# The first norm of a four-layer model taken apart: input rows in quarters, modulation in two parts, first projections inside the norm

### What is the reference?

```python
mod = (_silu(L0_c) @ L0_wmod).reshape(L0_c.shape[0], 6, 1, -1)
sa, ca, ga, sb, cb, gb = (mod[:, 0], mod[:, 1], mod[:, 2], mod[:, 3], mod[:, 4], mod[:, 5])
ga = (2 * (ga >= 0) - 1) * jnp.maximum(jnp.abs(ga), 0.25)
gb = (2 * (gb >= 0) - 1) * jnp.maximum(jnp.abs(gb), 0.25)
h = _layernorm(x, axis=-1) * (1 + ca) + sa
x = x + ga * _L0_attn_ref(h, ...)   # 64 heads of 64, 8 key/value heads, window of 128, sinks
...
```

### Which lines change?

- The rows are copied in four parts. The modulation weights are copied in two parts, between the first and the second and between the second and the third of these; the constants come behind the rows. The weights of the first attention come in two parts, its output weights last.
- The modulation is packed anew (`c` of all four layers first) and put elsewhere in SBUF, so that one instruction of ScalarE and one of VectorE take the place of four each. Its products go to banks 4 to 7, and its gates are made in two parts, layer 0 first.
- The root of the variances is taken in two halves of 16 tiles, and the buffers of the first norm lie at the end of the working tile.
- `entry_pe`, `entry_dve` and `entry_act` replace the norm's functions at this place. They put the masks, the biases and the four first projections of the attention between the tiles of the norm; TensorE, VectorE and ScalarE each meet them at a fixed place in their own order. The attention then begins with its scores.
- GpSimd's preparation for the attention no longer waits for the end of the norm.

The projection code that moved into functions of its own is unchanged. The semaphores that the parts of the rows and weights borrow count to 32 at their later use.

```diff
          ("same32", 128), ("sel32", 128), ("lev", 8 * 128), ("split", 4)]
-MODS = [(f"{n}{l}", w) for l in range(4) for n, w in (("c", 16), ("w", 768))]
-L0A = [("wq", 4096), ("wo", 4096), ("wk", 1024), ("wv", 512), ("bq", 32), ("bk", 8),
-       ("bv", 512), ("bo", 1), ("sink", 64)]
+MODS = [(f"{n}{l}", w) for n, w in (("c", 16), ("w", 768)) for l in range(4)]
+L0A = [("wk", 1024), ("wv", 512), ("bq", 32), ("bk", 8), ("bv", 512), ("bo", 1), ("sink", 64),
+       ("wq", 4096), ("wo", 4096)]
 L0F = [("gk", 16), ("gb", 16), ("w1", 1024), ("w3", 1024), ("w2", 2048), ("sw1", 128),
...
     m = K()
-    m.M = views(k.T, MODS)
     r = Region(k.T, TW)
-    r.at = width(MODS)
+    r.at = 3076
+    m.tile = r.get(width(MODS))
+    m.M = views(m.tile, MODS)
+    m.c = m.tile[:, 0:64]
     m.e1, m.e2, m.sT, m.a, m.b = r.get(64), r.get(64), r.get(64), r.get(128), r.get(128)
     return m
...
 def modulation_out_act(k, e, ls):
     for l in ls:
         e.wait_ge(*k.s_mmm(l + 1))
-        k.ca.then(e.activation(k.modT[:, 96 * l:96 * l + 96], k.bank[l][:, 0:96], ACT.Copy, bias=0.0, scale=1.0))
+        k.ca.then(e.activation(k.modT[:, 96 * l:96 * l + 96], k.bank[4 + l][:, 0:96], ACT.Copy, bias=0.0, scale=1.0))
 
 
 def modulation_act(k, m, e):
     e.wait_ge(k.dsem["mods"], 16)
-    for l in range(4):
-        done(e.activation(m.e1[:, 16 * l:16 * l + 16], m.M[f"c{l}"], ACT.Exp, bias=0.0, scale=-1.0), k.s_mexp, l == 3)
+    e.activation(m.e1, m.c, ACT.Exp, bias=0.0, scale=-1.0).then_inc(k.s_mexp.sem, 1)
 
 
 def modulation_pe(k, m, e):
-    e.wait_ge(k.dsem["const"], 16)
+    e.wait_ge(k.dsem["mods"], 16)
     e.wait_ge(*k.s_msT(1))
     for l in range(4):
+        if l == 1:
+            e.wait_ge(k.dsem["out"], 16)
         for j in range(6):
-            done(e.matmul(k.bank[l][:, 16 * j:16 * j + 16], m.M[f"w{l}"][:, 128 * j:128 * j + 128],
+            done(e.matmul(k.bank[4 + l][:, 16 * j:16 * j + 16], m.M[f"w{l}"][:, 128 * j:128 * j + 128],
                           m.sT[:, 16 * l:16 * l + 16], start=True, stop=True), k.s_mmm, j == 5)
 
...
-
-
-def modulation_last_dve(k, m, e):
+    e.tensor_tensor(m.sT, m.c, m.e2, ALU.mult).then_inc(k.s_msT.sem, 1)
+
+
+def modulation_last_dve(k, m, e, l0, l1):
     c = k.cd
-    e.wait_ge(k.dsem["const"], 16)
-
-    e.wait_ge(k.ca.sem, 4)
-    v = k.modT[:, :].rearrange("p (l h j b) -> p (l h) j b", h=2, j=3, l=4)
+
+    e.wait_ge(k.ca.sem, l1)
+    v = k.modT[:, 96 * l0:96 * l1].rearrange("p (l h j b) -> p (l h) j b", h=2, j=3, b=16)
     g = v[:, :, 2, :]
-    a, b = (x.rearrange("p (l b) -> p l b", l=8) for x in (m.a, m.b))
+    a, b = (x[:, 32 * l0:32 * l1].rearrange("p (l b) -> p l b", b=16) for x in (m.a, m.b))
     c.hold(e)
...
 
+def entry_pe(k, n, a, e):
+    for i in range(NT):
+        c, j = divmod(i, 4)
+        e.wait_ge(*k.s_xn(i + 1))
+        if i == 0:
+            e.wait_ge(k.dsem["const"], 16)
+        past(e, k.s_h, 2 * (c - 3))
+        transpose(k, e, k.bank[c % 4][:, 128 * j:128 * j + 128], n.xn[i % 8]).then_inc(k.s_turned.sem, 1)
+        if i == 15:
+            e.wait_ge(*k.s_h(2))
+            e.wait_ge(*a.t_w)
+            attention_project_pe(k, a, e, "q0", 0)
+        elif i in (19, 25):
+            attention_project_pe(k, a, e, "k" if i == 19 else "v", 0)
+    attention_project_pe(k, a, e, "q1", 0)
+
+
+def entry_dve(k, m, n, a, e):
+    half = [slice(0, 16), slice(16, 32)]
+
+    def variance(h):
+        e.wait_ge(*k.s_aggr(16 * h + 16))
+        e.tensor_scalar(n.v1[:, half[h]], n.var[:, half[h]], 1e-5, None, ALU.add).then_inc(k.s_var.sem, 1)
+
+    def root(h):
+        e.wait_ge(*k.s_std(h + 1))
+        k.cd.then(e.reciprocal(n.rstd[:, half[h]], n.v1[:, half[h]]))
+
+    def normalise(first, last):
+        for i in range(first, last):
+            past(e, k.s_turned, i - 7)
+            e.tensor_scalar(n.xn[i % 8], k.X[:, i * 128:(i + 1) * 128], n.mean[:, i:i + 1], n.rstd[:, i:i + 1],
+                            ALU.subtract, ALU.mult).then_inc(k.s_xn.sem, 1)
+
+    e.wait_ge(k.dsem["x"], 16)
+    for i in range(8):
+        stats(k, e, i)
+    modulation_dve(k, m, e)
+    e.wait_ge(k.dsem["eb"], 16)
+    for i in range(8, 16):
+        stats(k, e, i)
+    variance(0)
+    e.wait_ge(k.dsem["l2f"], 16)
+    for i in range(16, 24):
+        stats(k, e, i)
+    modulation_last_dve(k, m, e, 0, 1)
+    root(0)
+    e.wait_ge(k.dsem["l3f"], 16)
+    for i in range(24, NT):
+        stats(k, e, i)
+    variance(1)
+    k.cd.hold(e)
+    normalise(0, 8)
+    root(1)
+    attention_masks_dve(k, a, e)
+    k.cd.hold(e)
+    normalise(8, 16)
+    modulation_last_dve(k, m, e, 1, 4)
+    normalise(16, 26)
+    attention_biases_dve(k, a, e)
+    attention_project_dve(k, a, e, "k", 0)
+    normalise(26, 30)
+    attention_project_dve(k, a, e, "v", 0)
+    normalise(30, NT)
+
+
+def entry_act(k, m, n, a, e):
+    modulation_act(k, m, e)
+    modulation_out_act(k, e, (0,))
+    for h in range(2):
+        if h == 1:
+            modulation_out_act(k, e, (1, 2))
+        v = n.v1[:, 16 * h:16 * h + 16]
+        e.wait_ge(*k.s_var(h + 1))
+        e.activation(v, v, ACT.Sqrt, bias=0.0, scale=1.0).then_inc(k.s_std.sem, 1)
+    modulation_out_act(k, e, (3,))
+    e.wait_ge(*k.s_mod(1))
+    for b in range(NB):
+        c = b // 2
+        e.wait_ge(*k.s_turned(4 * c + 4))
+        e.activation(k.HT[:, b * 256:(b + 1) * 256], k.bank[c % 4][:, (b % 2) * 256:(b % 2) * 256 + 256], ACT.Identity,
+                     scale=k.modT[:, n.s_c + 16 + b:n.s_c + 17 + b],
+                     bias=k.modT[:, n.s_c + b:n.s_c + b + 1]).then_inc(k.s_h.sem, 1)
+        if b == 8:
+            e.wait_ge(*a.t_w)
+            attention_project_act(k, a, e, 0)
+
+
...
 
 def attention_plan(k, l, no, w, t_w):
     a = K()
-    a.l, a.w, a.t_w, a.no = l, w, t_w, no
+    a.l, a.w, a.no = l, w, no
+    a.t_w, a.t_o = t_w
     a.nG, a.HG, a.d, a.CH = 8, 8, 64, 4
...
         piece(i, 2, high, (1,), "values", last=True)
         piece(j, 0, low, (1,), "values", last=True)
 
-    for step in ("q0", "k", "v", "q1"):
-        project(step, 0)
+    e.wait_ge(*k.s_h(16))
     e.wait_ge(*s["part"](5))
+    e.wait_ge(*a.t_o)
     for n, turning, leaving, ahead, kv in attention_rounds(a):
         if n is not None:
             scores(2 * n)
...
-def attention_dve(k, a, e):
-    s, w, c_ = a.s, a.w, k.cd
-    e.wait_ge(*k.s_h(16 * a.no + 16))
-    e.wait_ge(*a.t_w)
-    c_.then(e.tensor_scalar(a.nsink, w["sink"], -1.0, None, ALU.mult))
-
+def attention_masks_dve(k, a, e):
+    s = a.s
+    e.wait_ge(k.dsem["const"], 16)
     e.scalar_tensor_tensor(out=a.isold, in0=k.C["ident"], scalar=-NEG, in1=k.C["mwin"][:, 0:128], op0=ALU.mult,
                            op1=ALU.add).then_inc(s["part"].sem, 1)
     e.tensor_tensor(a.isnew, k.C["ident"], k.C["tri"], ALU.add).then_inc(s["part"].sem, 1)
+
+
+def attention_biases_dve(k, a, e):
+    s, w, c_ = a.s, a.w, k.cd
+    e.wait_ge(*a.t_w)
+    c_.then(e.tensor_scalar(a.nsink, w["sink"], -1.0, None, ALU.mult))
     for r in range(2):
         rows = slice(64 * r, 64 * r + 64)
         e.tensor_copy(a.bk[rows, :], w["bk"].rearrange("p (m r) -> p r m", r=2)[rows, r]).then_inc(s["part"].sem, 1)
     c_.hold(e)
     e.wait_ge(*s["part"](4))
-    e.wait_ge(*s["zero"](4))
+
...
         e.tensor_tensor(x, x, a.acc[:, 0:256], ALU.add).then_inc(s["x"].sem, 1)
         e.wait_ge(*s["x"](b + 1))
 
+    e.wait_ge(*k.s_h(14))
     e.memset(a.Sb[2][:, :], 0.0).then_inc(s["part"].sem, 1)
-    project("k", 0)
-    project("v", 0)
+    e.wait_ge(*s["zero"](4))
     for n, turning, leaving, ahead, kv in attention_rounds(a):
         if n is not None:
             project("q1", n)
...
 
 def attention_pool(k, a, e):
     s, c_ = a.s, k.cq
-    e.wait_ge(*k.s_h(16 * a.no + 16))
-    e.wait_ge(*a.t_w)
     for pt in a.PT:
         e.memset(pt[:, 512:1536], 0.0).then_inc(s["zero"].sem, 1)
     for x in range(2):
         e.wait_ge(*s["zero"](2 + x))
+        e.wait_ge(k.dsem["const"], 16)
         e.tensor_copy(a.turnedmask[64 * x:64 * x + 64, :],
                       k.C["mwin"][64 - 64 * x:128 - 64 * x, 128:256]).then_inc(s["zero"].sem, 1)
     e.wait_ge(*s["zero"](4))
         e.tensor_tensor(tk.rearrange("p (t h) -> p t h", t=2), ng.rearrange("p (t h) -> p t h", t=2),
                         a.w["sink"][:, q0:q0 + 4].unsqueeze(1).broadcast_to([P, 2, 4]), ALU.add).then_inc(s["sshift"].sem, 1)
 
+    e.wait_ge(*a.t_w)
     both(0)
     sinks(0)
     for i in range(a.units):
...
-        d = {n: (s, 16) for n, s in k.dsem.items()}
+        d = {n: (s, 32 if n in ("eb", "l1f", "l2f", "l3f", "out") else 16) for n, s in k.dsem.items()}
         sm = views(k.W3, SM)
         mod = modulation_plan(k)
         r = lambda: Region(k.T, TW)
         ln = [None] * 8
-        ln[0] = layernorm_plan(k, 0, 0, 0, r(), 0)
-        a0 = attention_plan(k, 0, 0, views(k.W1, L0A), d["l0a"])
+        ln[0] = layernorm_plan(k, 0, 0, 0, Region(k.T[:, TW - 1024:TW], 1024), 0)
```

(137 more changed lines are left out.)

### What did one profiled run look like?

The page is one execution under the profiler, slowest core; times in us unless marked ns, Lnnn a source line. Parts: engine busy times, 40 slices in busy tenths (PEclk is TensorE's granted clock), DMA queues, the critical chain, the costliest instruction groups (busy, mean ns, idle before and its releaser), DMA issues.

```text
span 3855.2 us, 93891 instructions
## 1 busy us (share of the span) xinstructions
PE 3537.3 (92%) x32902; PEld 2466.6 (64%) x32902; DVE 3046.5 (79%) x11273; ACT 2232.6 (58%) x6991; POOL 1449.0 (38%) x1750
## 2 busy tenths in 40 slices
PE   7999999999999989899989978989987999899965
PEld 5888888888888866666644433335555666555543
DVE  6888888888888866667769976777885787778781
ACT  5988988988888842257754433433433222367621
POOL 2455555554554510135538856530100000222217
PEclk8999999999999989969999989999997999889967
DMA  3000000000000012210000000000000000000023
GB/s 130 3 3 3 3 3 3 3 3 3 3 3 3 3 53 85 71 67 2 2 1 1 0 12 0 1 1 1 1 1 34 1 1 1 1 34 2 2 83 49
DMA packets 30898, 64.59 MB, mean 17 GB/s; under 512 B 3424, under 2 KB 19808, under 8 KB 29152
## 3 DMA queue, kind: packets, MB, share of 16 engines
q1 hardware_dynamic: 24288, 52.29, 3.9%
q0 software_dynamic: 6144, 6.30, 1.0%
HBM read 49.93 MB, written 8.65 MB: 15 GB/s over the span
## 4 chain that ended last, share of the span: by engine, by line
PE 70%; DVE 17%; ACT 5%; issue 5%; POOL 2%; DMA 1%; DVEq 0%; POOLq 0%; ACTq 0%; SPq 0%
PE ps L176 9%; PE ps L536 8%; PE ps L496 7%; PE ps L473 6%; PE ps L520 6%; PE ps L1679 3%; PE ps L1650 3%; PE ps L1648 3%; PE ps L2354 3%; PE ps L2341 2%; DVE gbbc L2393 2%; PE ps L1019 2%; DVE gbbc L2382 2%; PE ps L997 2%; DVE gbbc L2388 2%
## 5 line engine op out<-in xcount | busy, mean ns | idle before, releaser
L741 ACT ACTIVATE T<-T 128x128 f32<-128x128 f32 x1024 | 397.0, 398 | 8.5 <-DVE T L662 8.5
L741 ACT ACTIVATE W<-T 128x128 f32<-128x128 f32 x1024 | 397.1, 399 | 3.7 <-DVE T L662 3.7
L642 DVE CUSTOM_DVE_ANT_0 T<-ps,C 128x128 f32<-128x128 f32 x1536 | 380.6, 285 | 0.0
L652 DVE COPY_PREDICATED W<-gbbc,ps 128x512 f32<-128x512 int32 x512 | 342.7, 722 | 3.1 <-PE ps L176 2.6
L536 PE MATMUL ps<-W,gbbc 64*64 64x128 f32 (+1 forms) x6912 | 316.4, 310 | 2.1 <-DVE W L652 1.2
L496 PE MATMUL ps<-T 64*64 64x192 f32 (+2 forms) x8192 | 313.9, 290 | 4.1 <-DVE T L642 4.1
L176 PE MATMUL ps<-C,T 128*128 128x128 f32 (+1 forms) x1620 | 263.8, 300 | 49.7 <-DVE T L307 18.8
L1246 POOL TENSOR_TENSOR QK<-T,QK 128x512 fp32r<-128x512 f32 x128 | 162.3, 1277 | 385.8 <-ACT T L1206 263.0
L496 PEld LDWEIGHTS ps<-T 64*64 64x64 f32 x8192 | 255.0, 133 | 78.3 <-issue 45.4
L536 PEld LDWEIGHTS ps<-W,gbbc 64*64 64x64 f32 x6912 | 279.8, 132 | 25.0 <-PE ps L536 18.9
L832 POOL TENSOR_TENSOR W<-W,T 128x512 f32<-128x512 f32 x256 | 261.0, 1041 | 77.8 <-DVE T L669 77.8
(11 more groups left out here) (427 smaller groups left out, 8811.6 us busy)
## 6 DMA issues: line engine op xcount, KB each, us to landing
T<-crow_dram SPq DMA_DIRECT2D x128, 128.0 KB, 3.0
W<-in_l1f_dram SPq DMA_DIRECT2D x1, 6152.0 KB, 18.0
W<-in_l0a_dram SPq DMA_DIRECT2D x1, 5172.5 KB, 25.6
W<-in_l2f_dram SPq DMA_DIRECT2D x1, 3160.0 KB, 10.3
W<-in_l3f_dram SPq DMA_DIRECT2D x1, 3076.0 KB, 9.8
W<-in_sm_dram SPq DMA_DIRECT2D x1, 2729.0 KB, 9.1
W<-in_l0f_dram SPq DMA_DIRECT2D x1, 2256.0 KB, 30.4
X<-in_x_dram SPq DMA_DIRECT2D x1, 2048.0 KB, 7.7
```

The lines of the kernel that those rows point to most:

```text
L642: done(e.tensor_tensor_reduce(sm[:, at:at + 128], src, m, 1.0, -3.0e38, ALU.add, ALU.max, mx[:, col:col + 1]), s["masked"], x == (3 if ban ...
L652: e.copy_predicated(a.PT[t % 2][:, 512 + 512 * j:1024 + 512 * j].rearrange("p (h w) -> p h w", h=4), is_.unsqueeze(1).broadcast_to([P, 4, ...
L741: done(e.activation(a.Pr[i % 4][:, at:at + w_], a.Sm[i % 2][:, at:at + w_], ACT.Exp, bias=a.ngs[i % 4][:, c:c + 1], scale=a.scale, accum_o ...
```

### How fast was the old version?

| | before |
|---|---|
| time, median of 3 runs | 3850.78 us (3842.77 to 3852.43) |
| time of the profiled execution | 3856.91 us |
| its span | 3855.2 us, mean granted clock 0.944 |
| PE busy | 3537.3 us (92%) |
| DVE busy | 3046.5 us (79%) |
| ACT busy | 2232.6 us (58%) |
| POOL busy | 1449.0 us (38%) |
| the chain that ended last | PE 70%, DVE 17%, ACT 5%, issue 5% |

### What happened to the run time?

New time over old: 0.9976, so close to no change.

The change took 3843.14 us (median of 20 runs) against 3850.85 us (20 runs) of the kernel before. The medians are 7.7 us apart. The ratio over the runs is 0.9976, 95% interval 0.9966 to 0.9985: 0.24% faster, some 9 us. The profiled execution took 3849.24 us.

What follows compares the result with a forecast made beforehand. TensorE was taken to bound the unchanged attention behind the first 44 us; first scores moving from 44.1 to 35.7 us gain 8.4 us, plus about 1 us at full clock, giving 3841 us, 8 times in 10 between 3833 and 3849 us.

Steps and rivals of the forecast that it cites:

- The statistics start near 5 us: Entry, first norm: with a quarter of the rows the statistics start near 5 us, instead of waiting for all until 8.55 us.
- The modulation's products leave the chain, near 9 to 20 us: Entry, TensorE: the modulation's products, 10.44 us on the chain, leave it; only layer 0's share must precede the norm's output.
- VectorE carries about 13 us from the first tile of the norm to the last: First norm: VectorE carries masks, biases, remaining gates and two projections between its tiles of 0.26 us, about 13 us in all.
- TensorE waits some 2 us for the copy of the query: First norm, twentieth tile: TensorE meets the key projection and waits some 2 us for ScalarE's copy of the query.
- The first scores come at about 35.7 us, a gain of 8.4 us: Start of the attention: last tile normalised at about 34 us, first scores at about 35.7 us against 44.1, gaining 8.4 us.
- About 1 us more if TensorE enters the attention at full clock: Start of the attention: about 1 us more gain comes if TensorE enters it at full clock.
- A start without half clock would give 3836 us: Way to a clear gain: the attention starts without the half clock, at about 3836 us; chance of faster 0.41.
- The other side: half clock for 40 us longer, 3862 us: Interrupted transposes leave TensorE at clock 0.50 for 40 us longer, losing 20 us against 8.4, 3862 us; chance of slower 0.05.

### Why was the prediction right, and which of its terms was too small?

The prediction was 3841 us, 0.25% below, between 3833 and 3849 us, just inside the bound of no change. Measured: 3843.14 us, 0.24% below, interval 0.15 to 0.34%.

**The main cause.** The change moves the first scores from 44.0 to 33.9 us, and from there the kernel runs as before. Before, TensorE's modulation waited until 14.98 us for the constants and ended at 25.4 us, the norm's output, which waited for all of it, at 36.3 us, and the four projections followed one after the other to 44.1 us. Now the modulation starts at 8.94 us and is off the chain, the statistics start with the first quarter of the rows at 4.59 us, and the projections run between the tiles. Two executions of each kernel, by the lines of the scores' products and of the attention's output scaling (min/median/max ns, first to last start). The kernel before, first and second trace:

```profile
L496 PE MATMUL ps<-T x8192: 216/322/579, 44.0 to 1359.9; 64*64 64x192 f32 x99, 64*64 64x128 f32 x52, 64*64 64x64 f32 x49
L712 DVE TENSOR_SCALAR gbbc<-ps,W,modT x16: 532/534/543, 149.6 to 1378.7; 128x256 f32<-128x256 f32 x16
```

```profile
L496 PE MATMUL ps<-T x8192: 216/322/579, 44.0 to 1353.8; 64*64 64x192 f32 x99, 64*64 64x128 f32 x52, 64*64 64x64 f32 x49
L712 DVE TENSOR_SCALAR gbbc<-ps,W,modT x16: 534/535/544, 143.5 to 1372.6; 128x256 f32<-128x256 f32 x16
```

The change, first and second trace:

```profile
L586 PE MATMUL ps<-T x8192: 216/322/374, 33.9 to 1342.8; 64*64 64x192 f32 x99, 64*64 64x128 f32 x52, 64*64 64x64 f32 x49
L813 DVE TENSOR_SCALAR gbbc<-ps,W,modT x16: 534/535/544, 132.8 to 1361.7; 128x256 f32<-128x256 f32 x16
```

```profile
L586 PE MATMUL ps<-T x8192: 216/322/524, 33.5 to 1345.5; 64*64 64x192 f32 x99, 64*64 64x64 f32 x53, 64*64 64x128 f32 x48
L813 DVE TENSOR_SCALAR gbbc<-ps,W,modT x16: 534/535/543, 135.7 to 1364.4; 128x256 f32<-128x256 f32 x16
```

From the first scores to the last output scaling these are 1334.7, 1328.6, 1327.8 and 1330.9 us. Six more traces, of kernels with one part of the change undone, with added products, or with everything behind the first attention left out, lie between 1328.0 and 1330.7 us. Only the first trace of the kernel before, on which the prediction had to rest, stands out, by about 6 us, for its long half clock (23.9 us, the second trace 6.8 us). With everything behind the first attention left out, the kernel took 1387.31 us before and 1378.02 us after: 9.3 us, which is the 0.24% of the full kernel.

**What the parts are worth.** With the four projections alone put back behind the norm, the first scores came at 40.6 us, 6.7 us later; with the rows and the modulation in one transfer each, at 38.7 us, 4.8 us later. Together that is 1.4 us more than the 10.1 us of the whole change, so a part of either is hidden while the other is missing. The kernel's times do not show what each is worth: ratios to the kernel before of 1.0001 (0.9980 to 1.0023) and 1.0008 (0.9988 to 1.0028).

Point by point:

- *The statistics start near 5 us.* Right: 4.59 us.
- *The modulation's products leave the chain, near 9 to 20 us.* Right: 8.94 to 19.33 us (10.39 us), no longer on the chain of waits. With the rows and the modulation in one transfer each they began at 13.82 us only and were off it too, as the norm's output waits for layer 0's share alone.
- *VectorE carries about 13 us from the first tile of the norm to the last.* The size is right, 19.75 to 32.42 us, 12.7 us; but 1.2 us of it VectorE waited for the key projection, and from 22.70 to 29.62 us the chain ran over TensorE and ScalarE.
- *TensorE waits some 2 us for the copy of the query.* It waited 1.38 us.
- *The first scores come at about 35.7 us, a gain of 8.4 us.* This is the term that was mis-sized: they came at 33.92 us, a gain of 10.1 us. 1.1 us of the missing 1.8 us lie at the end of the statistics (19.6 us, not 20.7), the rest between the tiles of the norm and behind the last one.
- *About 1 us more if TensorE enters the attention at full clock.* It did: the granted clock was 1.00 between 34 and 36 us in three traces of the change's entry. But behind the first scores no gain is seen: from there to the last output scaling these traces took 1327.8, 1330.9 and 1330.7 us, two traces of the kernel before with 6.8 and 10.2 us of half clock 1328.6 and 1328.5 us. The full clock did not last, either: in the second trace of the change it was at 0.50 from 38 to 40 us and again from 48 to 50 us. Added products that keep TensorE busy through the projections of the kernel before gave 0.8 us, with everything behind the first attention left out (1387.31 to 1386.50 us).
- *A start without half clock would give 3836 us.* The first trace of the change had none from 34 to 70 us, and its execution took 3849.24 us; what such a start gains is less than what later stages vary by: the 20 runs of the change lie between 3830.76 and 3856.6 us.
- *The other side: half clock for 40 us longer, 3862 us.* It did not come. Half clock between 34 and 70 us added up to 0, 6.9 and 6.8 us in three traces of the change's entry (each 2 us stretch counts (1 - clock) x 2 us / 0.5), against 23.9, 6.8 and 10.2 us in three of the kernel before's.

The forecast landed well, but partly by luck: its 8.4 us was 1.7 us short at the first scores, and the 1 us that it added for the clock, which no trace shows as a gain behind them, made up more than half of that.

### What carries over to other kernels?

Here the entry was worth about what it moved the first instruction of the stage that bounds the kernel (10.1 us there, 9.3 us in time): read that one start in both traces and compare, before looking at any later difference. When one pair of traces shows gains and losses behind the changed place, trace each kernel again, or cut both behind it: here the kernels cut behind the first attention told 9.3 us within 4 us of scatter, where the full ones scattered by 16 to 37 us. Work that depends on a first piece only (a projection of one sample, a gate of one layer) can go inside the stage that makes the pieces, as long as it is put where its inputs are long ready; TensorE's wait of 1.38 us for the copied query, and VectorE's of 1.20 us behind it, show the place that was a little early.

### What did the runs show of the hardware?

- The same kernel keeps TensorE at half clock for different times in the same fill: 23.9 us and 6.8 us in two traces of the kernel before, 0 and 6.9 us in two of the change. A wait between the products alone does not decide it: in both traces of the change TensorE waited 1.95 us ahead of the products at 45.75 and 46.98 us, and behind it the clock stayed at 1.00 in the first and fell to 0.50 in the second. The 17 us between the first two cost 6.1 us at the end of the attention. The Trainium skill, page "TensorE: Matmul & The Clock Gate", section "Part 1: The HAM clock gate (the "warmup" mystery)", says of the slow products at the start of a kernel that their number varies from run to run of one kernel and that no specific count should be fitted; these traces show the same inside a stage.
- Parts of 416 to 1152 KB, issued back to back, kept the transfers going nearly as well as whole ones: 425 GB/s between 4.7 and 20 us, against 441 GB/s between 8.55 and 22.9 us before. The constants, behind the rows and the modulation in both kernels, landed at 15.3 us, against 14.9 us. The Trainium skill, page "DMA: Bandwidth & Descriptors", section "Bandwidth", advises transfers of 1 MiB or more for at least 75% of the peak, by measurements of transfers that GpSimd issues. Here SyncE issues them, and with others queued behind them the parts moved 4% less per time than the whole ones, in the two stretches above.
- In the last stage VectorE and ScalarE went on 7 us after the last recorded product of TensorE that they waited for, at the same instruction in six of seven full traces, of both kernels, while GpSimd's gathers were under way. The profile finds no instruction that released them ("remote"). What causes it stays open; it was not taken apart here, since the kernel before has it too.
